# Windows of 8 and 20 heads, a tile a slot, and the shifted products moved to GpSimd

## The edit

- The windows hold 8 and 20 heads: 23 and 47 tiles, opening in slots 11 and 31 where they opened in 19 and 31. Slots 11 to 30 take one tile each, two in every fourth; slot 31 takes three, later ones four.
- GpSimd makes the shifted products of heads 1 to 31. It starts a head's after the third weighing of the head before. VectorE makes those of head 0.
- VectorE's own products without the turned context (`own_products_alone`, which needs no transpose on TensorE) are used from head 12 on, where they were from head 20 on, and stand behind the fifth weighing.
- In the first eleven slots the convolution units rotate through six banks, the tiles' three among them.
- The dense heads' steps take only positions in which no fresh tile starts. Heads 0 to 7 are fetched after slot 32, the other 20 after the last tile; they are added between the dense heads.
- Second halves of `sum_pairs`, ranks, slots and tails stand elsewhere in the order of the first eleven slots; the first loads are all issued by SyncE, with the skip value a column of the taps.

```diff
-WINDOWS = [16, 12]
+WINDOWS = [8, 20]
...
 def positions(s):
-    return 8 if s >= H else 6
+    return 8 if s >= H else 6 if s >= opens(NW - 1) else 4 if s % QUAD == 1 else 2
...
+    return table + [[]] * (SLOTS - len(table)) + [list(range(LAST, DENSE))]
...
-            if left and (s >= SLOTS or p % 4 == 1):
+            if left and (s >= SLOTS or p % 2 == 0 and PLAN[s][p][1] is None):
...
+def last_added(d):
+    i = d - DENSE
+    return list(range(min(DENSE, LAST + max(0, 6 * i - 4)), min(DENSE, LAST + 6 * i + 2)))
...
+FREE = NU * opens(0)
+ALL_BANKS = YB + 3
+def bank_of(no):
+    return no % ALL_BANKS if no < FREE else no % YB
...
+            def products(h):      # GpSimd
+                c, p = c_in[:, h % 2], pair[:, h % 2]
+                own = c[:, :, 0:CH]
+                pool.wait_ge(s_c[h % 2], 16 * (h // 2 + 1))
+                if h >= 2:
+                    pool.wait_ge(s_wt, NU * (h - 1) + 3)
+                pool.wait_ge(s_prod, h)
+                nc.gpsimd.tensor_tensor(p[:, :, 0:D0].rearrange("p n (d c) -> p n d c", d=3), repeated(own), shifted(own, B), ALU.mult)
+                nc.gpsimd.tensor_tensor(p[:, :, D4:REC], c[:, :, 0:CH // 2], c[:, :, CH // 2:CH], ALU.mult).then_inc(s_prod, 1)
...
+                if 2 <= s + 1 < H:          # GpSimd, ahead of the slot's scatter
+                    products(s + 1)
...
-                if no >= YB:
-                    pe.wait_ge(s_wt, no - YB + 1)
+                if bank_free(no):
+                    pe.wait_ge(s_wt, bank_free(no))
...
-                    product = pe.matmul(y_ps[no % YB][:, 0:hi - lo], toep[:, h % 2, (r - n) * P:(r - n + 1) * P],
+                    product = pe.matmul(unit_ps[bank_of(no)][:, 0:hi - lo], toep[:, h % 2, (r - n) * P:(r - n + 1) * P],
...
-                if 1 <= s <= H:             # VectorE
+                if opens(0) <= s <= H:
                     sum_pairs(s - 1, 1)
...
+                if 1 <= s < opens(0):       # behind weigh(s, 3)
+                    sum_pairs(s - 1, 1)
...
                 if following:
-                    products(s + 1)
                     q_sums(s + 1)
...
                     weigh(s, 4)
+                if following and s + 1 >= ALONE:
+                    own_products_alone(s + 1)
...
                     weigh(s, 6)
-                if following and s + 1 >= ALONE:
-                    own_products_alone(s + 1)
```

More of the change, by code:

```diff
@@ L136, in done_slot @@
     return next(s for s in range(SLOTS) if any(kind == "B" and a == last for kind, a, b in PLAN[s]))
+LAST = FIRST[-1]
 def gathers():
     table, s, j = [], 0, 0
-    while j < DENSE:
+    while j < LAST:
         some = []
-        while j < DENSE and len(some) < (1 if s <= H else 4) and done_slot(window_of_head(j)) < s:
+        while j < LAST and len(some) < 4 and s > H and done_slot(window_of_head(j)) < s:
             some.append(j)
@@ L148, in gathers @@
         s += 1
-    return table
+    return table + [[]] * (SLOTS - len(table)) + [list(range(LAST, DENSE))]
 GATHER = gathers()
@@ L175 @@
 ALL = plan_all()
-END = max(SLOTS, len(GATHER) + 1, max(s for s, p in ALL) + 1)
+END = max(SLOTS, max(s for s, p in ALL)) + 1
+def last_added(d):
+    i = d - DENSE
+    return list(range(min(DENSE, LAST + max(0, 6 * i - 4)), min(DENSE, LAST + 6 * i + 2)))
 def ended_all(s):
-    return [ALL[s, p][1] for p in range(8) if (s, p) in ALL and ALL[s, p][0] == "O" and ALL[s, p][2] == 3]
+    order = []
+    for p in range(8):
+        kind, d, i = ALL.get((s, p), (None, 0, 0))
+        if kind == "H" and i == 3:
+            order += [(False, h) for h in last_added(d)]
+        elif kind == "O" and i == 3:
+            order.append((True, d))
+    return order
 EARLY = sum(len(some) for some in GATHER[:H + 1])
@@ L209, with bank_free, tile_bank_free, build @@
 BATCHES = {1: (4, 8)} | {4 * b - 3: (4 * b, 4 * b + 4) for b in range(2, NQ)}
+FREE = NU * opens(0)
+ALL_BANKS = YB + 3
+def bank_of(no):
+    return no % ALL_BANKS if no < FREE else no % YB
+def bank_free(no):
+    return max([i + 1 for i in range(max(0, no - 2 * ALL_BANKS), no) if bank_of(i) == bank_of(no)], default=0)
+def tile_bank_free(bank):
+    return max(i + 1 for i in range(FREE) if bank_of(i) == bank)
 def batch_count(h):
-    return 1 if h == 0 else 2 if h < 4 else 2 + h // 4
-def build(nc, x_t, x_turned, c_t, c_flat, taps, skip, w_r, w_a, w_b, consts, out_t):
+    return h + 1 if h < 2 else 3 if h < 4 else 3 + h // 4
+def build(nc, x_t, x_turned, c_t, c_flat, taps, w_r, w_a, w_b, consts, out_t):
     padded = nc.dram_tensor("padded_taps", [H, PAD], F32, kind="Internal").ap()
@@ L240, in build @@
         wr, wr_c = sb("wr", [P, NB, E]), sb("wr_centred", [P, NB, E])
-        skips = sb("skips", [H, 1])
         x = sb("x", [P, H, L])
@@ L251, in build @@
         strips = wt[:, :, 0:W0].rearrange("p n (d c) -> p n d c", d=3)
-        kp = wt[0:H].rearrange("p n c -> p (n c)")[:, 0:PAD]
+        taps_mem = wt[0:H].rearrange("p n c -> p (n c)")
+        kp, skips = taps_mem[:, 0:PAD], taps_mem[:, PAD:PAD + 1]
         x2t = sb("x2_turned", [P, NB, CH])
@@ L291, in build @@
         xg_ps, h_ps, o_ps = bank("xg_ps"), bank("h_ps"), bank("o_ps")
+        unit_ps = [*y_ps, xg_ps, h_ps, o_ps]
         s_first, s_const, s_taps, s_padd, s_padw = sem("first_consts"), sem("const_loaded"), sem("taps_loaded"), sem("padded_step"), sem("padded_written")
@@ L416, in store_all @@
                 sp.dma_start(out_t[d], x[:, d, :]).then_inc(s_out, 16)
+            sp.dma_start(taps_mem[:, P:PAD + 1], taps).then_inc(s_taps, 16)
             load_x(0)
@@ L421, in _ @@
             load_c(0)
+            sp.wait_ge(s_padd, 1)
+            sp.dma_start(padded, kp).then_inc(s_padw, 16)
             load_x(1)
+            sp.wait_ge(s_padw, 16)
+            load_toeplitz(0)
+            load_c_row(1)
             load_c(1)
-            load_c_row(1)
             sp.dma_start(wr[:], w_r.rearrange("(c p) e -> p c e", p=P)).then_inc(s_wr, 16)
@@ L427, in _ @@
             load_x(2)
-            load_x(3)
-            sp.wait_ge(s_padw, 16)
             load_x_turned(0)
-            for h in range(4, 8):
+            for h in range(3, 8):
                 load_x(h)
             def weights(s):
-                n = s - 3
-                if 0 <= n < NB:
+                n, inner = divmod(s - 3, 2)
+                if 0 <= n < NB and inner == 0:
                     sp.dma_start(wa[:, :, n, :], w_a[:, n * P:(n + 1) * P, :].rearrange("e p n -> p e n")).then_inc(s_wa, 16)
+                elif 0 <= n < NB:
                     part = slice(2 * n, 2 * n + 2)
@@ L453, in _ @@
                 weights(s)
-                for p, (kind, a, b) in enumerate(steps_at(s)):
+                for p in range(8):
+                    kind, a, b = steps_at(s)[p] if p < len(steps_at(s)) else (None, None, None)
                     if p == 2 and s + 2 < ALONE:
@@ L469, in _ @@
                 for w in [s - 2] if s < SLOTS else [s - 2, s - 1, s] if s == SLOTS else [s]:
[L470 to L473, removed]
+                    for through, h in ended_all(w):
+                        if through:
+                            store_all(h)
+                        else:
+                            store(h)
+                    if w <= SLOTS:
+                        for h in fetched(w - 1):
+                            store(h)
                 for win in range(NW):
@@ L480, in _ @@
                     ahead += 1
+            for h in last_added(H):
+                store(h)
             sp.wait_ge(s_out, 16 * H)
@@ L529, in fetch @@
                                                  bass.IndirectOffsetOnAxis(out_of[:, k, h:h + 1], 0)).then_inc(s_g[i], 16)
+            def products(h):
[7 more added lines that the diff above has]
+                nc.gpsimd.tensor_tensor(p[:, :, D4:REC], c[:, :, 0:CH // 2], c[:, :, CH // 2:CH], ALU.mult).then_inc(s_prod, 1)
             nc.gpsimd.memset(minus_half[:], -0.5).then_inc(s_set, 1)
             nc.gpsimd.memset(zeros[:], 0.0).then_inc(s_set, 1)
-            pool.wait_ge(s_set, 2)
+            nc.gpsimd.memset(rstd1[:, 0:1], 1.0).then_inc(s_set, 1)
+            pool.wait_ge(s_set, 3)
+            power(shift1[:, 0:1], rstd1[:, 0:1], s_set)
+            pool.wait_ge(s_set, 4)
             scale1(0, 1, 1)
-            scale1(1, 4, 2)
+            scale1(1, 2, 2)
+            products(1)
+            scale1(2, 4, 3)
             for s in range(END):
@@ L567, in moments1 @@
             def moments1(h, turned):
+                off = xn[:, h, :] if h < XR else junk[:]
                 act.wait_ge(s_x[h % 8], 16 * (h // 8 + 1))
-                if turned:
+                if h >= XR:
                     act.wait_ge(s_qT, turned)
@@ L574, in moments1 @@
                     act.wait_ge(s_dev1, h)
-                nc.scalar.activation(junk[:], x[:, h, :], ACT.Copy, accum_out=total1[:, h:h + 1]).then_inc(s_mo1, 1)
```

(81 more changed lines are left out.)

## What the kernel has to compute

```python
# attention stand-in: k = v = c (ctx), q = layernorm(x); per head, i and j run over its 8 rows
kv  = einsum('bhil,bhjl->bijhl', c, c)
out = causal_convolution(kv, ssm_kernel[h], along l, length 512) + kv * D[h]
x2  = x + einsum('bijhl,bhil->bjhl', out, q)
# mixture of experts: t = layernorm(x2), 4096 rows of 512, 8 experts of rank 128, the best two
w   = softmax(t / norm(t) @ router_w); top two, their weights scaled to a sum of 1
y   = x2 + sum over the chosen e of w[e] * (t @ Wa[e] @ Wb[e])
```

## Where the time went without the edit

| what | value |
|---|---|
| median of three runs | 710.62 us (710.34 to 712.38) |
| the profiled execution, its span | 711.64 us, 709.8 us |
| busy: TensorE, VectorE, ScalarE, GpSimd | 640.9, 540.5, 337.6, 178.1 us |
| chain that ended last, by engine | TensorE 60%, VectorE 27%, DMA 6%, issue 5% |
| granted TensorE clock, mean | 0.987 of full |

### Profiler output for the unedited kernel

The page is one execution under the profiler, slowest core; times in us unless marked ns, Lnnn a source line. Parts: engine busy times, 40 slices in busy tenths (PEclk is TensorE's granted clock), DMA queues, the critical chain, the costliest instruction groups (busy, mean ns, idle before and its releaser), DMA issues.

```text
span 709.8 us, 10972 instructions
## 1 busy us (share of the span) xinstructions
PE 640.9 (90%) x3260; PEld 481.7 (68%) x3260; DVE 540.5 (76%) x1078; ACT 337.6 (48%) x877; POOL 178.1 (25%) x184
## 2 busy tenths in 40 slices
PE   3988988888988898789999999999989999999994
PEld 2766766667767677567777778777767766775442
DVE  2799998999999999978888898889887433610147
ACT  4455443444534554255556566455534465564000
POOL 1000053017106303400160006000510077300660
PEclk9999999999999999899999999999999999999998
DMA  8347468226234523764465445444565389984783
GB/s 261 94 133 233 139 187 245 96 84 225 80 96 145 189 91 100 236 185 139 139 239 157 141 137 200 150 141 139 175 219 161 105 300 397 339 288 184 216 285 141
DMA packets 85736, 127.98 MB, mean 180 GB/s; under 512 B 8048, under 2 KB 40432, under 8 KB 85680
## 3 DMA queue, kind: packets, MB, share of 16 engines
q1 hardware_dynamic: 76432, 97.51, 43.2%
q0 software_dynamic: 8960, 29.37, 11.6%
q10 hardware_dynamic: 288, 0.41, 0.3%
HBM read 79.73 MB, written 47.53 MB: 179 GB/s over the span
## 4 chain that ended last, share of the span: by engine, by line
PE 60%; DVE 27%; DMA 6%; issue 5%; SPq 2%; ACT 1%; DVEq 0%; ACTq 0%
PE y L778 25%; PE h_ps L844 8%; PE o_ps L863 7%; DVE weighted L1087 4%; PE y L915 4%; PE y L888 4%; PE xg_ps L826 4%; DVE weighted L1084 4%; DVE pair L1046 2%; DVE qs L1053 2%; PE m_ps L802 2%; DVE weighted L1073 2%; DMA weighted<-in_x_turned_dram 2%; DVE weighted L1089 2%; DVE weighted L1070 2%
## 5 line engine op out<-in xcount | busy, mean ns | idle before, releaser
L778 PE MATMUL y<-pair,toep 128*128 128x320 f32 (+1 forms) x1280 | 345.0, 414 | 18.5 <-DVE weighted L1073 6.8
L778 PEld LDWEIGHTS y<-pair,toep 128*128 128x128 f32 x1280 | 234.1, 193 | 78.4 <-issue 15.8
L487 POOL TENSOR_TENSOR rstd<-ve,minus_half 128x2 f32<-128x2 f32 (+3 forms) x25 | 21.2, 848 | 369.1 <-DVE ve L1009 368.9
L844 PEld LDWEIGHTS h_ps<-wa,xg_turned 128*128 128x128 f32 x560 | 71.1, 193 | 35.3 <-issue 35.3
L1073 DVE TENSOR_TENSOR weighted<-y,qs 128x320 f32<-128x320 f32 x128 | 62.2, 486 | 27.4 <-PE y L778 25.3
L844 PE MATMUL h_ps<-wa,xg_turned 128*128 x560 | 77.1, 281 | 3.4 <-ACT hidden_turned L636 3.1
L512 POOL DMA_INDIRECT sorted_rows<-xn,slot_of x56 | 73.5, 1313 | 23.9 <-issue 14.9
L863 PE MATMUL o_ps<-wb,hidden_turned 128*128 x140 | 73.6, 608 | 0.8 <-ACT hidden_turned L636 0.8
L564 ACT COPY weighted<-weighted 128x288 f32<-128x288 f32 x64 | 28.3, 442 | 91.8 <-DVE weighted L1073 91.8
L1087 DVE TENSOR_TENSOR weighted<-weighted 128x768 f32<-128x768 f32 x64 | 61.3, 958 | 5.9 <-DMA weighted<-in_x_turned_dram 3.7
L1070 DVE TENSOR_TENSOR weighted<-y,qs 128x256 f32<-128x256 f32 x128 | 53.7, 419 | 12.2 <-PE y L778 11.4
(11 more groups left out here) (131 smaller groups left out, 876.5 us busy)
## 6 DMA issues: line engine op xcount, KB each, us to landing
xg<-sorted_rows SPq DMA_DIRECT2D x70, 256.0 KB, 3.6
outputs<-yo SPq DMA_DIRECT2D x70, 256.0 KB, 2.7
c_in<-in_c_t_dram SPq DMA_DIRECT2D x32, 352.0 KB, 4.9
x<-in_x_t_dram SPq DMA_DIRECT2D x32, 256.0 KB, 5.4
weighted<-in_x_turned_dram SPq DMA_DIRECT2D x32, 256.0 KB, 3.3
out_dram<-x SPq DMA_DIRECT2D x32, 256.0 KB, 2.9
toep<-padded_taps SPq DMA_DIRECT2D x31, 256.0 KB, 4.3
sorted_rows<-zeros SPq DMA_DIRECT2D x23, 256.0 KB, 3.9
```

Source lines behind the costliest of these rows:

```text
L778: product = pe.matmul(y_ps[no % YB][:, 0:hi - lo], toep[:, h % 2, (r - n) * P:(r - n + 1) * P], pair[:, h % 2, n, lo:hi], start=(n == 0), ...
L844: product = pe.matmul(h_ps[:, 0:RANK], xgt[:, n * P:(n + 1) * P], wa_flat[:, bass.ds(offsets[t] + n * RANK, RANK)], start=(n == 0), stop=( ...
```

## On the chip

The kernel now needs 15.3% more time.

The changed kernel takes 819.54 us, median of four runs (815.2 to 821.89), against 710.48 us before: 1.153 times as long, 95% interval 1.150 to 1.156. Its profiled execution took 815.2 us, with a span of 813.4 us. The forecast was 688 us.

What follows compares the result with a forecast made beforehand. VectorE was taken to set the pace in slots 1 to 18, TensorE in slots 19 to 30. From 710.6 us, less 16 (slots 1 to 10) and 37 (slots 11 to 30), plus 30.5 (tail): 688 us, range 667 to 726.

Steps and rivals of the forecast that it cites:

- The change takes 1.67 us a slot off VectorE, so slots 1 to 10 cost it 12.6 us.: Slots 1 to 10: without the shifted product VectorE needs some 12.6 us, a slot 13.2; ten slots give back 16 us.
- GpSimd's product may hold up VectorE's sums; then 740 us, one chance in four.: All slots: GpSimd's SBUF reads hold up VectorE's sums, each slot loses 1.67 us again; 740 us, chance one in four.
- Slots 11 to 30 take 15.1 us: Slots 11 to 30, one and a quarter tiles each: TensorE and VectorE 14.3 us each, counted as 15.1 us a slot.
- Slots 11 to 30 give back 37 us.: Slots 11 to 30: twenty slots take 302 us where they took 339, giving back 37 us.
- The tail gets 13 more tiles at 2.35 us, 30.5 us.: Tail: 44 tiles where it had 31; 13 more at 2.35 us of TensorE add 30.5 us.
- The six banks help slots 1 to 10, the fetches run beside the dense heads.: Slots 1 to 10 take 13.2 us with six banks and few waits; the last twenty fetches run beside dense heads' steps.

## Afterwards

### Why the prediction was wrong

The main cause: GpSimd's products hold up VectorE for longer than they relieve it. With VectorE making the products again, and all else as changed, the kernel takes 756.65 us instead of 819.54: 63 of the 109 us. Another 40 us go with the windows of 8 and 20 heads with a tile a slot, and what the code ties to them (716.93 us with the old windows put back as well), and 6 us with all the rest. These shares hold for parts put back in this order. In the kernel before, with nothing but the products moved, they cost 35.4 us: there heads 18 to 31, where TensorE has three tiles a slot, took 0.7 us longer each (19.21 to 19.92), while in the changed kernel these heads lost 1.5 (18.25 to 19.79). The windows alone were not run.

- *The change takes 1.67 us a slot off VectorE, so slots 1 to 10 cost it 12.6 us.* This step failed: it set the hold-up by GpSimd at nothing. It even took too little off, since the products are 1.75 and 0.42 us. But GpSimd's product of 128x1536 values takes 3.46 us, and VectorE's operations with both inputs in SBUF did not run beside it: a sum of 0.95 us took 3.88, ending 0.81 us after the product; weighings, with one input from PSUM, kept their 0.42 us. VectorE is 582.6 us busy; with the products back it is 554.9, of which 67.3 are the products. So 582.6 less 487.6, 95 us or 3.06 us a head, are hold-up by busy times, against 2.17 us a head of work removed. (Operations overlap a little at their ends; adding up what the lengthened ones took beyond their usual time gives 86 us, 2.8 us a head.) VectorE is 28 us longer busy. The rest of the 58.5 us by which the two spans differ is left to TensorE's waits for the late sums and to its lower clock: for the same 3196 matmuls it is 20.3 us longer busy, at a mean granted clock of 0.928 against 0.948. No run separates these two.
- *GpSimd's product may hold up VectorE's sums; then 740 us, one chance in four.* The mechanism was right, its size was not. It was priced as if each slot lost the 1.67 us again that VectorE had shed; it lost nearly as long as GpSimd's product takes, some 3 us. Runs beside it show the mechanism itself: with GpSimd multiplying the same values into memory that nothing reads, the kernel took 116 us more than without; with GpSimd filling the same memory with constants, 0.6 us less. The Trainium skill, "SBUF — State Buffer", section "Who interferes with whom", states that a VectorE instruction with two SBUF inputs and a GpSimd instruction that reads SBUF exclude each other for the whole instruction, and that one which only writes does not take part. This case's traces agree on each point (3.88 us, 0.42 us, and products of VectorE of at most 1.76 us beside the fills).
- *Slots 11 to 30 take 15.1 us: 14.3 us of work for VectorE and as much for TensorE, and 0.8 for waiting.* VectorE's work was right, the rest was not: this step left out the hold-up and made the waiting too small. In the changed kernel heads 11 to 30 were 19.6 us apart: 14.2 us of VectorE's work, 2.6 of hold-up and 2.8 in which VectorE stood still. TensorE was busy for 16.1 us a head, at a granted clock of 0.93. With VectorE making the products they were 18.1 apart, 16.1 of them VectorE's work, products included, and 2.0 idle; TensorE was idle for 2.5. So two engines with nearly the same work wait for each other without GpSimd too: TensorE waited 47.1 us for VectorE's weighings (21 times), of which the sixth stands behind VectorE's own products and sums, and VectorE 30.2 us for TensorE (24 times). Moving the own products behind the seventh weighing didn't help: 773.05 us, TensorE then waits for them.
- *Slots 11 to 30 give back 37 us.* From head 11 to head 30 the changed kernel took 371.8 us and the one before 332.1, so these slots cost 39.7 us, and the windows have their part in it. With VectorE making the products, heads 10 to 18 took 18.5 us each, and 15.8 with the old windows put back: 22 us more in all. Of these 2.8 us a head 1.9 are work of VectorE (16.2 us busy against 14.3), as its own products without the turned context, some 2.5 us in six operations instead of one of 0.68, begin eight heads earlier with the new windows. The forecast had that work in its 14.3 us. Heads 18 to 31, with 1.75 tiles fewer, worth 4.1 us of TensorE, won only 1.3 us each, 17 in all, since VectorE's 16.6 us a head are the same with either windows. The tail's 33 us, next, were to be paid out of this gain.
- *The tail gets 13 more tiles at 2.35 us, 30.5 us.* Right, but for 3 us that no run explains: from the last sum of q to the end the span grew by 33.5 us, at 2.35 us a tile, and putting the old windows back took 33 us off.
- *The six banks help slots 1 to 10, the fetches run beside the dense heads.* Small, as far as shown. With products on VectorE the first ten heads were 14.56 us apart with the new windows and 14.37 with the old, before 14.83. By head 10 the kernel with the old windows put back was 5.9 us ahead of the one before, at the end 4.9 us behind it; which part lost the 10.8 us is not shown.

### What to carry to other kernels

Before elementwise work goes from VectorE to GpSimd, look where the inputs of both engines' operations lie: if GpSimd reads SBUF while VectorE's operations take two inputs from there, the price is nearly GpSimd's time (here some 3 us of hold-up a head, beside a product of 3.46 us), to be set against the VectorE time saved (2.17 us). Where an engine sets the pace with the other close behind, a slot's time is more than the larger of the two sums (here 18.1 us for 16.1 of VectorE's work): follow one slot's order and look for a stretch in which one engine gives the other nothing. And work that hides behind an engine's own pace costs its full price (here 2.35 us a tile) once it is moved to a tail in which only that engine works.

### What was not expected of the hardware

- GpSimd's product of 128x1536 float32 values took 3.46 us, 1.98 times VectorE's 1.75. The Trainium skill, "GPSIMD Engine Reference", section "Elementwise — side-by-side cycle accounting", has 1.96 for an addition of 2048 float32 values. The trace's ratio, of a multiplication, is close to it.
- GpSimd nearly always went first here because its wait, for the third weighing, let it start during VectorE's fourth weighing, which reads PSUM: 0.39 us before the sum in the timeline shown.
- TensorE's clock fell behind short pauses, too. After a pause of 3.35 us and some 1.5 us of work, the granted clock was 0.50 from 150.0 to 153.2 us, the level of 1.2 GHz: eight matmuls of 256 columns took 3.58 us and the eight of 320 columns behind them, nearly all at 2.4 GHz, 2.44. In the stretch from 100 to 200 us the mean was 0.86, where it was 1.00 in the kernel before. In the kernel before with the products on GpSimd it stayed at 0.985 over the span; there TensorE stood still for more than 2 us three times between the first and the last sum of q, in the changed kernel 29 times. That the pauses lower the clock is read from this coincidence; no run tests it alone.
